# A two-layer decoder kernel: the first shared expert block ahead of the router, and weight splits moved on ScalarE and GpSimd

## The chip, the cores and the metric

The kernel runs on the 8 cores of one Trainium2 chip. Sixteen sequences of 128 tokens are shared out, two to a core; the cores do the same work on different data and exchange nothing. The time is that of the device in microseconds, from start to end of the slowest core.

## What is computed

Six steps, each on a layer norm of the running `x` and added to it. The change lies at the seam of the second and the third, so the third is what matters here:

```python
x = x + _L0_attn_ref(_layernorm(x), ...)     # 16 heads, causal
x = x + _L0_xattn_ref(_layernorm(x), ctx_1024, ...)   # three key resolutions
x = x + _L0_ffn_ref(_layernorm(x), ...)      # experts, below
x = x + _L1_attn_ref(_layernorm(x), ...)     # gated linear attention
x = x + _L1_xattn_ref(_layernorm(x), ctx_1024, ...)
x = x + _L1_ffn_ref(_layernorm(x), ...)      # ternary weights

def _L0_ffn_ref(...):                        # D 256, 704 shared rows, 16 experts of 128, top 2
    shared = silu(x @ shared_w_gate.T) * (x @ shared_w_up.T) @ shared_w_down.T
    shared = shared * sigmoid(x @ shared_gate_w.T)
    probs = softmax(x @ gate_w.T)
    rw, sel = top_k(probs, 2);  rw = rw / rw.sum()
    combine = zeros.at[rows, sel].set(rw)
    g, h = split(einsum('nd,edf->nef', x, w_gate_up))
    return einsum('nef,efd,ne->nd', silu(g) * h, w_down, combine) + shared
```

## The kernel before

Each engine's program is written out by hand as a list of calls, and semaphores tie the lists together; an engine works its list strictly in order. All weights are loaded by SyncE ahead of the stage in question.

The experts are 22 blocks `b`: the shared rows make blocks 0 to 5 (128 rows each, the last 64), the sixteen experts blocks 6 to 21. Both sequences of a core go through a block together (256 columns). A block is `gate_up(b)`: 12 products on TensorE; `e_silu(b)` on ScalarE; `e_hidden(b)` on VectorE, which multiplies SiLU of the gate by the other half and leaves `hh(b)`; and `plain_down(b)` (shared blocks) or `down(b)` on TensorE. TensorE is given `gate_up` two blocks ahead of the down product of a block.

The up products run on operands of the rounded type fp32r. So each operand is split in a rounded high part and a low part, the rest, and three products are summed: high weights by high input, low weights by high input, high weights by low input. For the weights of a block ScalarE makes the high part, `w_high(b)`, and GpSimd the low, `w_low(b)`, in three buffers used in turn (`NW` = 3). `dn_high(e)` and `dn_low(e)` do the same for the down weights of expert `e`. For the input ScalarE makes `e_x_high(t)` and VectorE `e_x_low(t)` from the transposed norm in PSUM, for sequence t = 0, 1; `copy_T(L_E,t)` is a plain copy of it, used by the router alone.

The layer norm of a sequence ahead of the experts is a line over four engines: VectorE's statistics and variance (L1481 to L1485), GpSimd's power −1/2 (`ln`, L412), VectorE's `ln_apply` (L1500) which raises `ln_xn`, TensorE's transposes (`ln_T`, L953). The low part of the input is L1645, the high part L693, the plain copy L576.

The router's products give the logits. VectorE copies them (L1819), takes the maximum (L1709) and the difference (L1711), two comparisons for ranking follow per sequence (L1716, L1717). ScalarE takes two exponentials (L807, L809), and then loads the table of SiLU (L810), ahead of its first `e_silu` (L780). `e_hidden` is L1783, `w_high` L680, `w_low` L483, `dn_low` L488, `gate_up` L1247, `plain_down` L1262. `keep_warm(n)` multiplies the identity by itself n times for nobody; `m_k` and `m_values` (`m_vals` on ScalarE) prepare the fifth step from the context. Line 939 is the helper of all other products, the router's among them.

`w_high(b)` of a buffer's second use waits until the products of its first are done:

```python
if b < NW:
    act.wait_ge(S["x_done"], nth(L_A, T - 1))
else:
    act.wait_ge(S["gu_ps"], b - NW + 1)
```

Of the kernel before, what the change touches and what calls it, by code (L numbers as in the profile page):

```python
# [34 lines left out]
NB = NS + NE  # L35
# [58 lines left out]
def build(nc, A, out):  # L94
    with ExitStack() as ctx:
# [3 lines left out]
        S = {n: ctx.enter_context(nc.semaphore(n)) for n in SEMS}  # L99
# [125 lines left out]
        NU, NW, NDN, NH = 4, 3, 4, 4  # L225
# [43 lines left out]
        L_A, L_X, L_E, L_G, L_M, L_F = range(LAYERS)  # L269
# [6 lines left out]
        def nth(layer, t):  # L276

            return layer * T + t + 1

        def two(ap):  # L280
            return ap.rearrange("p (c t) -> p c t", c=DC)

        def rows_of(b):

            return min(FE, FS - b * FE) if b < NS else FE

        def gate_up_of(b):

            if b < NS:
                return s_gu[:, :, :, b * FE:b * FE + rows_of(b)]  # L290
            return e_gu[:, b - NS].rearrange("p c (g n) -> p g c n", g=2)
# [6 lines left out]
        def half_of(w, b):  # L298

            n = rows_of(b)  # L300
            if n > FE // 2:
                return w[:, :, :, 0:n]
            return w.rearrange("p g c n -> p (g c n)")[:, 0:2 * DC * n].rearrange("p (c g n) -> p g c n", c=DC, g=2)
# [8 lines left out]
        def wait_weights(engine, b):  # L312
            if b < NS:
                engine.wait_ge(S["ld_shared"], 2 * DMA)
            else:
                engine.wait_ge(S[f"ld_e{(b - NS) // 4}"], 2 * DMA)

        def ln_ps(layer, t):
            bank = own(t) if layer == L_X else (6 if layer == L_E else 4) + t
            return PS[:, bank, 0:D]  # L320
# [85 lines left out]
        def _(gp):  # L406

            def ln(layer, t):

                i = nth(layer, t) - 1  # L410
                gp.wait_ge(S["ln_var"], i + 1)
                gp.tensor_tensor(ln_rs[:, i:i + 1], ln_var[:, i:i + 1], mhalf[:, 0:1], ALU.pow)\  # L412
                    .then_inc(S["ln_rstd"], 1)
# [65 lines left out]
            def w_low(b):  # L479

                n = rows_of(b)
                gp.wait_ge(S["w_high"], b + 1)
                gp.tensor_tensor(half_of(wgu_low[b % NW], b), gate_up_of(b),  # L483
                                 half_of(wgu_high[b % NW].bitcast(F32), b), ALU.subtract).then_inc(S["w_low"], 1)

            def dn_low(e):
                gp.wait_ge(S["dn_high"], e + 1)
                gp.tensor_tensor(wdn_low[:, e % NDN], e_dn[:, e, :], wdn_high.bitcast(F32)[:, e % NDN], ALU.subtract)\  # L488
                    .then_inc(S["dn_low"], 1)
# [33 lines left out]
            w_low(0)  # L523
            dn_low(0)
            ln(L_E,0)
            ln(L_E,1)
            w_low(1)
            w_low(2)
            dn_low(1)
            dn_low(2)  # L530
            for b in range(NW, NB):
                w_low(b)
                if 3 <= b - NS < NE - 1:
                    dn_low(b - NS)
# [35 lines left out]
        def _(act):  # L570
            def copy_T(layer, t):
                act.wait_ge(S["ln_T_ps"], nth(layer, t))
                if layer == L_E:

                    act.wait_ge(S["e_xlow"], t + 1)
                act.activation(xnT[:, :, t, :], two(ln_ps(layer, t)), ACT.Copy).then_inc(S["ln_T"], 1)  # L576
# [45 lines left out]
            def m_vals():  # L622
                act.wait_ge(S["m_v_ps"], 1)
                act.activation(m_v.rearrange("p t d -> p (t d)"), PS[:, 2, :], ACT.Copy).then_inc(S["m_v"], 1)
# [33 lines left out]
            def x_ctxT(t):  # L658
                act.wait_ge(S["x_cT_ps"], t + 1)
                act.activation(cxT[:, t], two(PS[:, own(t), 0:D]), ACT.Copy).then_inc(S["x_cT"], 1)  # L660
# [10 lines left out]
            def w_high(b):  # L671

                n = rows_of(b)
                wait_weights(act, b)
# [5 lines that stand above are left out]
                act.activation(half_of(wgu_high[b % NW], b), gate_up_of(b), ACT.Copy).then_inc(S["w_high"], 1)  # L680
# [10 lines left out]
            def e_x_high(t):  # L691
                act.wait_ge(S["ln_T_ps"], nth(L_E, t))
                act.activation(x_high[:, :, t, :], two(ln_ps(L_E, t)), ACT.Copy).then_inc(S["e_xhigh"], 1)  # L693
# [68 lines left out]
            w_high(0)  # L762
            x_ctxT(1)
            e_x_high(0)
            copy_T(L_E,0)
            m_k()
            e_x_high(1)
            copy_T(L_E,1)
            w_high(1)
            w_high(2)  # L770
            m_vals()


            def e_silu(b):
# [37 lines left out]
            for b in range(NB):  # L812
                e_silu(b)
                if 3 <= b + 2 - NS < NE - 1:
                    dn_high(b + 2 - NS)
                if not plain(b):
                    e_hidden_high(b)
                if b + NW < NB:
                    w_high(b + NW)
                if 1 <= b <= 4:  # L820
                    next(preparing)
# [114 lines left out]
        def _(pe):  # L936
# [5 lines left out]
            def keep_warm(n, bank=0, operand=ident):  # L942


                for _ in range(n):
                    pe.matmul(PS[:, bank, 0:P], operand, operand, start=True, stop=True)  # L946
# [277 lines left out]
            x_out(1)  # L1224
            m_values()
            ln_T(L_E,1)
            keep_warm(6)


            def gate_up(b):  # L1230
                n = rows_of(b)
                pe.wait_ge(S["w_low"], b + 1)
                if b == 0:
                    pe.wait_ge(S["e_xhigh"], T)
                if b >= NU:
                    pe.wait_ge(S["hh"], b - NU + 1)
                elif b == 2:
                    pe.wait_ge(S["m_v"], 1)
                halves = ((wgu_high, x_high), (wgu_low, x_high), (wgu_high, x_low))
                steps = [(w, x, c) for w, x in halves for c in range(DC)]  # L1240

                for g in range(2) if n > FE // 2 else (slice(0, 2),):
                    for i, (w, x, c) in enumerate(steps):
                        if b == 0 and x is x_low and c == 0:
                            pe.wait_ge(S["e_xlow"], T)
                        ps = PS[0:n, b % NU, g * D:(g + 1) * D] if n > FE // 2 else PS[0:2 * n, b % NU, 0:T * P]
                        m = pe.matmul(ps, half_of(w[b % NW], b)[:, g, c, :], x[:, c, :, :].rearrange("p t k -> p (t k)"),  # L1247
                                      start=(i == 0), stop=(i == len(steps) - 1))
                m.then_inc(S["gu_ps"], 1)
# [27 lines left out]
                m.then_inc(S["d_ps"], 1)  # L1277


            pe.wait_ge(S["ln_T"], nth(L_E, T - 1))  # L1280
            pe.wait_ge(S["ld_router"], DMA)
            pe.wait_ge(S["m_k"], 1)
# [1 line left out]
                m = product(PS[:, 4, t * (NE + 1):(t + 1) * (NE + 1)], lambda c: xnT[:, c, t, :],  # L1284
                            lambda c: gwT[:, c, :])
            m.then_inc(S["r_ps"], 1)
            gate_up(0)
            gate_up(1)
            for b in range(NB):
                if b + 2 < NB:  # L1290
# [808 lines left out]
```

## Time and profile before

| | us |
|---|---|
| median of 3 runs | 171.85 |
| lowest and highest | 170.7 and 172.57 |
| the profiled execution | 173.22 |
| span of its slowest core (core 5) | 171.3 |
| spans of all cores | 168.4 to 171.3 |

The profile follows the slowest core through one execution. A span runs from the first to the last instruction of a core; the rest of the execution's time lies around it. In the lists that follow, times are counted from the start of the span. PEld is TensorE's weight load, which overlaps its products; a product of two f32 operands makes two records, one of fp32r operands makes one.

### The profile page before, as it was taken

The page shows a single profiled execution, that of the slowest core. Times are in us where ns is not written, and L with a number is a line of the kernel's source. Part 1 is how long each engine was busy: PE and PEld are TensorE (multiplying, and loading weights), DVE is VectorE, ACT ScalarE, POOL GpSimd, SP SyncE. Part 2 cuts the span into 40 slices and gives each one's busy share as a digit, 9 for nine tenths or more (in the row PEclk, how much of TensorE's full clock was granted, in tenths as well). Part 3 has the DMA queues.
Part 4 walks back from the last instruction along what each step waited for, and adds up shares of the span by engine and source line. Part 5 has one row for each costly group of instructions (what it writes and reads, how often), then busy time and mean ns, then how long its engine had stood idle before and what let it go on. Part 6 is the DMA issues. An engine that isn't in the chain of part 4 may idle for free.

```text
span 171.3 us, 3360 instructions; the slowest of 8 cores (168.4 to 171.3 us)
## 1 busy us (share of the span) xinstructions
PE 162.0 (95%) x1134; PEld 142.4 (83%) x1134; DVE 114.5 (67%) x349; ACT 94.2 (55%) x243; POOL 81.8 (48%) x116
## 2 busy tenths in 40 slices
PE   7999999997999999989999999999998999999873
PEld 7987898866588799869999899999995868898652
DVE  3537470848587795542798588888787479757671
ACT  2013594253589977237954677777541658263320
POOL 4305500394346471515966889999902013024541
PEclk9999987998589999999999999999999999999999
DMA  4999999999600087000000000000000000000001
GB/s 132 194 290 299 328 332 328 321 317 337 218 36 2 4 230 278 4 0 0 0 4 0 2 0 4 0 0 4 2 0 0 2 4 0 0 0 0 4 0 61
DMA packets 4240, 16.00 MB, mean 93 GB/s; under 512 B 1120, under 2 KB 1536, under 8 KB 3200
## 3 DMA queue, kind: packets, MB, share of 16 engines
q1 hardware_dynamic: 3936, 15.72, 29.3%
q8 instruction: 9, 0.15, 0.3%
q10 hardware_dynamic: 288, 0.07, 0.2%
q14 instruction: 7, 0.06, 0.1%
HBM read 15.53 MB, written 0.26 MB: 92 GB/s over the span
## 4 chain that ended last, share of the span: by engine, by line
PE 86%; DVE 6%; ACT 3%; issue 2%; POOL 1%; DVEq 0%; POOLq 0%; ACTq 0%
PE PS L939 20%; PE PS L1247 18%; PE PS L1126 7%; PE PS L1275 6%; PE PS L946 4%; PE PS L1008 4%; PE PS L1106 4%; PE PS L1262 4%; PE PS L1087 3%; PE PS L999 2%; PE PS L953 2%; PE PS L1354 2%; ACT on_chip_xnT L576 1%; PE PS L990 1%; PE PS L1363 1%
## 5 line engine op out<-in xcount | busy, mean ns | idle before, releaser
L1247 PE MATMUL PS<-on_chip_halves 128*128 128x256 f32 x258 | 35.3, 287 | 0.0
L1247 PEld LDWEIGHTS PS<-on_chip_halves 128*128 128x128 f32 x258 | 32.7, 192 | 0.6 <-issue 0.3
L483 POOL TENSOR_TENSOR on_chip_halves<-on_chip_e_gu,on_chip_halves 128x512 fp32r<-128x512 f32 x16 | 21.9, 1371 | 4.9 <-ACT on_chip_halves L680 3.8
L412 POOL TENSOR_TENSOR on_chip_ln_rs<-on_chip_ln_varsb,on_chip_mhalf 128x1 f32<-128x1 f32 x12 | 6.7, 556 | 28.5 <-DVE on_chip_ln_varsb L1485 27.4
L576 ACT ACTIVATE on_chip_xnT<-PS 128x256 f32<-128x256 f32 x12 | 4.6, 384 | 20.3 <-PE PS L953 17.3
L1795 DVE SCALAR_TENSOR_TENSOR on_chip_X<-PS,on_chip_comb_sb,on_chip_X 128x256 f32<-128x256 f32 x34 | 15.0, 477 | 0.5 <-PE PS L1262 0.2
L1783 DVE TENSOR_TENSOR on_chip_work<-PS,on_chip_work 128x256 f32<-128x256 f32 (+1 forms) x22 | 9.3, 422 | 7.9 <-ACT on_chip_work L780 7.9
L1275 PE MATMUL PS<-on_chip_halves 128*128 128x256 f32 x90 | 13.1, 283 | 0.0
L780 ACT ACTIVATE on_chip_work<-PS 128x256 f32<-128x256 f32 (+1 forms) x22 | 8.4, 383 | 7.9 <-PE PS L1247 6.3
L1275 PEld LDWEIGHTS PS<-on_chip_halves 128*128 128x128 f32 x90 | 11.8, 192 | 0.0
L488 POOL TENSOR_TENSOR on_chip_halves<-on_chip_e_dn,on_chip_halves 128x256 fp32r<-128x256 f32 x15 | 11.1, 741 | 0.5 <-ACT on_chip_halves L689 0.5
L483 POOL TENSOR_TENSOR on_chip_halves<-on_chip_s_gu,on_chip_halves 128x512 fp32r<-128x512 f32 (+1 forms) x6 | 7.6, 1285 | 7.6 <-ACT on_chip_halves L680 7.6
L637 ACT ACTIVATE on_chip_work<-PS,on_chip_x_bias_sb 128x128 f32<-128x128 f32 x32 | 9.2, 382 | 3.2 <-DVE on_chip_x_bias_sb L1606 3.2
L1787 DVE TENSOR_TENSOR on_chip_halves<-on_chip_work,on_chip_halves 128x256 fp32r<-128x256 f32 x15 | 10.0, 668 | 0.5 <-ACT on_chip_halves L786 0.5
L655 ACT ACTIVATE on_chip_work<-PS 128x512 f32<-128x512 f32 (+1 forms) x16 | 8.5, 561 | 2.9 <-PE PS L1106 2.9
L1106 PEld LDWEIGHTS PS<-on_chip_const,on_chip_work 128*128 128x128 f32 x56 | 7.1, 158 | 3.4 <-issue 3.2
L680 ACT ACTIVATE on_chip_halves<-on_chip_e_gu 128x512 fp32r<-128x512 f32 x16 | 9.9, 619 | 0.0
L476 POOL TENSOR_TENSOR on_chip_work<-on_chip_work,on_chip_mx 128x256 f32<-128x256 f32 (+1 forms) x16 | 7.8, 512 | 3.7 <-DVE on_chip_mx L1596 3.7
L1522 DVE CUSTOM_DVE_ANT_0 on_chip_work<-PS,on_chip_nA 128x128 f32<-128x128 f32 x32 | 7.2, 288 | 3.5 <-PE PS L990 3.5
L1106 PE MATMUL PS<-on_chip_const,on_chip_work 128*128 128x128 f32 x56 | 9.2, 292 | 0.0
L946 PE MATMUL PS<-on_chip_xq 128*128 128x128 f32 x40 | 7.8, 381 | 1.0 <-POOL on_chip_mhalf L425 1.0
L689 ACT ACTIVATE on_chip_halves<-on_chip_e_dn 128x256 fp32r<-128x256 f32 x15 | 6.3, 418 | 4.4 <-PE PS L1275 4.4
(210 smaller groups left out, 388.1 us busy)
## 6 DMA issues: line engine op xcount, KB each, us to landing
on_chip_e_gu<-e_gu SPq DMA_DIRECT2D x4, 1024.0 KB, 26.0
on_chip_e_dn<-e_dn SPq DMA_DIRECT2D x4, 512.0 KB, 28.9
on_chip_s_gu<-s_gu SPq DMA_DIRECT2D x1, 1408.0 KB, 18.1
on_chip_aw<-aw SPq DMA_DIRECT2D x2, 512.0 KB, 7.3
on_chip_xw<-xw SPq DMA_DIRECT2D x1, 1024.0 KB, 12.1
on_chip_mw<-mw SPq DMA_DIRECT2D x1, 1024.0 KB, 15.5
on_chip_late<-l_vg SPq DMA_DIRECT2D x1, 1024.0 KB, 7.9
on_chip_s_dn<-s_dn SPq DMA_DIRECT2D x1, 768.0 KB, 20.6
```

The lines of the kernel that those rows point to most:

```text
L483: gp.tensor_tensor(half_of(wgu_low[b % NW], b), gate_up_of(b), half_of(wgu_high[b % NW].bitcast(F32), b), ALU.subtract).then_inc(S["w_low" ...
L488: gp.tensor_tensor(wdn_low[:, e % NDN], e_dn[:, e, :], wdn_high.bitcast(F32)[:, e % NDN], ALU.subtract)\
L680: act.activation(half_of(wgu_high[b % NW], b), gate_up_of(b), ACT.Copy).then_inc(S["w_high"], 1)
L939: m = pe.matmul(ps, lhsT(c), rhs(c), start=(c == 0), stop=(c == chunks - 1))
L946: pe.matmul(PS[:, bank, 0:P], operand, operand, start=True, stop=True)
L1106: k = pe.transpose(PS[:, bank, i * P:(i + 1) * P], probs, ident)
L1126: k = pe.matmul(PS[:, bank, o:o + VW * max(1, 2 * level)], pT2[:, m % 4, i * P:(i + 1) * P], values, start=True, stop=True)
L1247: m = pe.matmul(ps, half_of(w[b % NW], b)[:, g, c, :], x[:, c, :, :].rearrange("p t k -> p (t k)"), start=(i == 0), stop=(i == len(steps) ...
L1275: m = pe.matmul(down_sum(b, t), h[:, b % NW, t * P:(t + 1) * P], w[:, e % NDN], start=(i == 0), stop=(i == len(halves) - 1))
L1783: dv.tensor_tensor(hh[0:n, b % NH, :], ups, sg[up, b % NU, :], ALU.mult).then_inc(S["hh"], 1)
L1787: dv.tensor_tensor(hh_low[:, b % NW, :], hh[:, b % NH, :], hh_high.bitcast(F32)[:, b % NW, :], ALU.subtract).then_inc(S["hh_low"], 1)
L1795: return dv.scalar_tensor_tensor(out=X[:, t], in0=ps, scalar=comb[:, t, w:w + 1], in1=X[:, t], op0=ALU.mult, op1=ALU.add)
```

## The change

On TensorE `gate_up(0)` stands ahead of the router's products, and `keep_warm` in front of both is called with 2 in place of 6. On ScalarE `w_high(1)` and `w_high(2)` stand behind `e_x_high(0)`, and `w_high(3)` behind `m_vals`, so that the loop over blocks no longer issues it at b = 0. On GpSimd `w_low(1)` stands between the two powers, `w_low(2)` behind a wait for the normalised input of sequence 1, and `w_low(3)` ahead of `dn_low(2)`. No operation is added or taken away but for the warming products.

```diff
             dn_low(0)
             ln(L_E,0)
+            w_low(1)
             ln(L_E,1)
-            w_low(1)
+            gp.wait_ge(S["ln_xn"], nth(L_E, 1))
             w_low(2)
             dn_low(1)
+            w_low(3)
             dn_low(2)
-            for b in range(NW, NB):
+            for b in range(NW + 1, NB):
                 w_low(b)
...
             e_x_high(0)
+            w_high(1)
+            w_high(2)
             copy_T(L_E,0)
             m_k()
             e_x_high(1)
             copy_T(L_E,1)
-            w_high(1)
-            w_high(2)
             m_vals()
+            w_high(3)
...
-                if b + NW < NB:
+                if b and b + NW < NB:
                     w_high(b + NW)
...
             ln_T(L_E,1)
-            keep_warm(6)
+            keep_warm(2)
...
+            gate_up(0)
             pe.wait_ge(S["ln_T"], nth(L_E, T - 1))
             pe.wait_ge(S["ld_router"], DMA)
             pe.wait_ge(S["m_k"], 1)
...
             m.then_inc(S["r_ps"], 1)
-            gate_up(0)
             gate_up(1)
```

How the lists of instructions stand, first TensorE around the router, before. `on_chip_gwT` are the router's weights, `on_chip_halves` the split operands of `gate_up`, `on_chip_s_dn` the shared down weights.

```order
L953 MATMUL PS<-on_chip_const,on_chip_xn 128x128 x2
L946 MATMUL PS<-on_chip_const 128x128 x6
L939 MATMUL PS<-on_chip_gwT,on_chip_xnT 128x17 x4
L1247 MATMUL PS<-on_chip_halves 128x256 x36
L1262 MATMUL PS<-on_chip_s_dn,on_chip_work 128x256 x2
```

The same place on TensorE now (the line numbers are three higher).

```order
L956 MATMUL PS<-on_chip_const,on_chip_xn 128x128 x2
L949 MATMUL PS<-on_chip_const 128x128 x2
L1250 MATMUL PS<-on_chip_halves 128x256 x12
L942 MATMUL PS<-on_chip_gwT,on_chip_xnT 128x17 x4
L1250 MATMUL PS<-on_chip_halves 128x256 x24
L1265 MATMUL PS<-on_chip_s_dn,on_chip_work 128x256 x2
```

Twelve of the 36 products moved ahead of the router's four, and four of the six warming products are gone.

GpSimd from the first weight split on, before. `on_chip_s_gu` are the shared up weights, `on_chip_e_dn` the experts' down weights, `on_chip_ln_rs` the norm's factor.

```order
L483 TENSOR_TENSOR on_chip_halves<-on_chip_s_gu,on_chip_halves 128x512
L488 TENSOR_TENSOR on_chip_halves<-on_chip_e_dn,on_chip_halves 128x256
L412 TENSOR_TENSOR on_chip_ln_rs<-on_chip_ln_varsb,on_chip_mhalf 128x1 x2
L483 TENSOR_TENSOR on_chip_halves<-on_chip_s_gu,on_chip_halves 128x512 x2
L488 TENSOR_TENSOR on_chip_halves<-on_chip_e_dn,on_chip_halves 128x256 x2
L483 TENSOR_TENSOR on_chip_halves<-on_chip_s_gu,on_chip_halves 128x512 x2
```

GpSimd now, from the same instruction on.

```order
L483 TENSOR_TENSOR on_chip_halves<-on_chip_s_gu,on_chip_halves 128x512
L488 TENSOR_TENSOR on_chip_halves<-on_chip_e_dn,on_chip_halves 128x256
L412 TENSOR_TENSOR on_chip_ln_rs<-on_chip_ln_varsb,on_chip_mhalf 128x1
L483 TENSOR_TENSOR on_chip_halves<-on_chip_s_gu,on_chip_halves 128x512
L412 TENSOR_TENSOR on_chip_ln_rs<-on_chip_ln_varsb,on_chip_mhalf 128x1
L483 TENSOR_TENSOR on_chip_halves<-on_chip_s_gu,on_chip_halves 128x512
L488 TENSOR_TENSOR on_chip_halves<-on_chip_e_dn,on_chip_halves 128x256
L483 TENSOR_TENSOR on_chip_halves<-on_chip_s_gu,on_chip_halves 128x512
L488 TENSOR_TENSOR on_chip_halves<-on_chip_e_dn,on_chip_halves 128x256
```

`w_low(1)` moved between the two powers, and `w_low(3)`, the last L483 here, ahead of `dn_low(2)`.

ScalarE between the first high part of the input and the table load, before.

```order
L693 ACTIVATE on_chip_halves<-PS 128x2x128
L576 ACTIVATE on_chip_xnT<-PS 128x2x128
L680 ACTIVATE on_chip_halves<-on_chip_s_gu 128x512 x2
L624 ACTIVATE on_chip_m_v_sb<-PS 128x512
L807 ACTIVATE on_chip_comb_sb<-on_chip_lg 128x2
L809 ACTIVATE on_chip_lg_exp<-on_chip_lg_exp 128x32
L810 ACT_TABLE_LOAD
```

ScalarE now.

```order
L682 ACTIVATE on_chip_halves<-on_chip_s_gu 128x512 x2
L578 ACTIVATE on_chip_xnT<-PS 128x2x128
L631 ACTIVATE on_chip_mkT<-PS,on_chip_cols 128x256 x2
L695 ACTIVATE on_chip_halves<-PS 128x2x128
L578 ACTIVATE on_chip_xnT<-PS 128x2x128
L626 ACTIVATE on_chip_m_v_sb<-PS 128x512
L682 ACTIVATE on_chip_halves<-on_chip_s_gu 128x512
L810 ACTIVATE on_chip_comb_sb<-on_chip_lg 128x2
L812 ACTIVATE on_chip_lg_exp<-on_chip_lg_exp 128x32
L813 ACT_TABLE_LOAD
```

Two splits (L680, now L682) moved ahead of the first copy, and a third, `w_high(3)`, from behind the first SiLU to ahead of the first exponential.

## Rows read from the trace of the kernel before

**Rows 1.** The head of the page.

```profile
span 171.3 us, 3360 instructions; the slowest of 8 cores (168.4 to 171.3 us)
```

**Rows 2.** The chain that ended last, in order of time: start us, us, what.

```profile
75.34 0.17 DVE on_chip_ln_varsb L1485
...
75.58 0.56 POOL on_chip_ln_rs L412
...
76.16 0.42 DVE on_chip_xn L1500
...
77.10 0.39 ACT on_chip_halves L693
...
77.52 0.43 DVE on_chip_halves L1645
...
78.04 0.39 ACT on_chip_xnT L576
...
78.47 1.06 PE PS L939 x8
79.54 4.41 PE PS L1247 x36
```

**Rows 3.** TensorE's weight loads in order of time: start us, us, what.

```profile
79.36 4.38 PEld L1247 LDWEIGHTS PS<-on_chip_halves 128*128 128x128 f32 x36
83.67 0.31 PEld L1262 LDWEIGHTS PS<-on_chip_s_dn,on_chip_work 128*128 128x128 f32 x2
```

**Rows 4.** Groups by line, whole span: duration ns min/median/max, first and last start us.

```profile
L1247 PE MATMUL PS<-on_chip_halves x258: 277/283/469, 79.4 to 125.4; 128*128 128x256 f32 x129
...
L1783 DVE TENSOR_TENSOR on_chip_work<-PS,on_chip_work x22: 409/424/428, 82.3 to 126.2; 128x256 f32<-128x256 f32 x21, 64x256 f32<-64x256 f32 x1
...
L1787 DVE TENSOR_TENSOR on_chip_halves<-on_chip_work,on_chip_halves x15: 415/759/760, 94.2 to 125.1; 128x256 fp32r<-128x256 f32 x15
...
L1746 DVE TENSOR_TENSOR on_chip_comb_sb<-on_chip_comb_sb,on_chip_wsum x1: 193/193/193, 93.1 to 93.1; 128x32 f32<-128x32 f32 x1
...
L483 POOL TENSOR_TENSOR on_chip_halves<-on_chip_s_gu,on_chip_halves x6: 916/1288/1477, 69.6 to 85.8; 128x512 fp32r<-128x512 f32 x5, 128x256 fp32r<-128x256 f32 x1
...
L680 ACT ACTIVATE on_chip_halves<-on_chip_s_gu x6: 423/622/632, 68.9 to 84.4; 128x512 fp32r<-128x512 f32 x5, 128x256 fp32r<-128x256 f32 x1
```

**Rows 5.** Two stretches: busy time of each engine, then granted clock, DMA share, GB/s.

```profile
76.00:80.00 4.00, 3.31 (x27) 3.12 (x28) 1.21 (x4) 3.38 (x9) 1.11 (x2) 1.00 0.00 0
136.00:171.00 35.00, 30.58 (x200) 24.83 (x200) 23.91 (x74) 14.39 (x33) 9.83 (x15) 1.00 0.03 8
```

**Rows 6.** ScalarE in order of time; in brackets its idle time before, and its releaser.

```profile
73.02 0.38 ACT L693 ACTIVATE on_chip_halves<-PS 128x256 fp32r<-128x256 f32 x1
75.92 0.38 ACT L576 ACTIVATE on_chip_xnT<-PS 128x256 f32<-128x256 f32 x1 [2.52 <-DVE on_chip_halves L1645]
...
78.32 1.14 ACT L680 ACTIVATE on_chip_halves<-on_chip_s_gu 128x512 fp32r<-128x512 f32 x2
...
80.63 1.28 ACT L810 ACT_TABLE_LOAD   x1
81.92 0.39 ACT L780 ACTIVATE on_chip_work<-PS 128x256 f32<-128x256 f32 x1
```

**Rows 7.** GpSimd in order of time, `w_low(1)` and `w_low(2)`.

```profile
79.02 1.28 POOL L483 TENSOR_TENSOR on_chip_halves<-on_chip_s_gu,on_chip_halves 128x512 fp32r<-128x512 f32 x1 [2.89 <-ACT on_chip_halves L680]
...
80.25 1.29 POOL L483 TENSOR_TENSOR on_chip_halves<-on_chip_s_gu,on_chip_halves 128x512 fp32r<-128x512 f32 x1
```

**Rows 8.** VectorE in order of time, from the logits to the second comparison.

```profile
79.58 0.19 DVE L1819 COPY on_chip_lg<-PS 128x34 f32<-128x34 f32 x1 [1.63 <-PE PS L939]
...
80.02 0.32 DVE L1711 TENSOR_TENSOR on_chip_lg_exp<-on_chip_lg,on_chip_l 128x32 f32<-128x32 f32 x1
82.34 0.43 DVE L1783 TENSOR_TENSOR on_chip_work<-PS,on_chip_work 128x256 f32<-128x256 f32 x1 [1.99 <-ACT on_chip_work L780]
...
83.15 1.51 DVE L1717 TENSOR_TENSOR on_chip_work<-on_chip_lg 128x256 f32<-128x256 f32 x1
```

## The prediction

> **What bounds the kernel now.** I read the head of the page, then the chain that ended last, then the four engines' instructions in order of time between 73 and 86 us. The profiled core ran 171.3 us [rows 1]; TensorE holds nearly the whole chain. Its one long excursion near the change is the layer norm of the second sequence in front of the experts: VectorE's variance to 75.49, GpSimd's power 75.58, VectorE's `xn` 76.16, TensorE's transposes, ScalarE's high part `e_x_high(1)` 77.10, VectorE's low part 77.52, ScalarE's plain copy 78.04, the router's products 78.47, and from 79.54 on 36 products of the first three shared blocks without a gap [rows 2]. Behind those stands `plain_down(0)`, whose weight load is issued at 83.67 [rows 3]; from there on TensorE goes block by block. So what the change is worth is read at that one place: **when can the first down product be issued**, against 83.67.
>
> The first three blocks do not need the router, and half of block 0 does not even need the low part. `gate_up(0)` waits for the high part alone, which ends at 77.49 [rows 2].
>
> **The change part by part.**
>
> *Block 0 ahead of the router.* `gate_up(0)` can be issued at 77.52 in place of after a router issued at 78.47: TensorE gains 78.47 − 77.52 = 0.95 us, if nothing else holds it. Its 12 products are issued 4.38/36 = 0.122 us apart [rows 3]. The first four use `x_high`: 4 × 0.122 = 0.49, so the fifth is due at 78.01, and the low part it waits for ends at 77.95 [rows 2]: no stall. The last is issued at 77.52 + 11 × 0.122 and lasts 0.28 [rows 4], done at 79.14. The router goes out at 77.52 + 12 × 0.122 = 78.98, its operand `copy_T(1)` being there since 78.43 [rows 2], so it is **0.51 us later** than before. Blocks 1 and 2 follow, and the same products are through 0.95 us early, at 82.72.
>
> *Fewer warming products.* Two calls in place of six, each two products of 128 columns. The six filled the wait for the copy; four of them now would stand ahead of block 0. TensorE stays at the granted clock of 1.00, its 2.4 GHz level, in this stretch and in the last 35 us, where it is idle 4.42 us in all [rows 5]. I price the clock at nothing.
>
> *ScalarE.* `w_high(1)` and `w_high(2)` took 1.14 us together behind the second copy [rows 6]. They move behind `e_x_high(0)`, which begins at 73.02, into the 2.52 us for which ScalarE is idle ahead of the copy of 75.92 [rows 6]: done by about 74.5, and that copy still waits for VectorE. Free. `m_vals` follows the second copy directly. `w_high(3)`, formerly behind the first SiLU, comes behind `m_vals` and waits for block 0 to be done (its buffer): 79.18, and 0.62 for itself [rows 4], so 79.80. Logits are not there before 80.28, so nothing on ScalarE is delayed.
>
> *GpSimd.* `w_low(1)` can start when `w_high(1)` is done (from 73.3, as these calls overlap by 2 × 0.62 − 1.14 = 0.10, to 73.92; say at 73.97) and takes 1.28 [rows 7]: over at 75.25. The power for sequence 1 behind it starts at 75.58, so 0.33 us is left. VectorE's operations beside it read one operand from SBUF and the other from PSUM, or one only. The gate product with PSUM never exceeded 428 ns while GpSimd worked beside it, but the low part with two operands in SBUF takes 415 ns at the least and 759 mostly [rows 4]. So this cover holds. The added wait for `ln_xn` holds `w_low(2)` until 76.58; behind it in GpSimd's queue stand `dn_low(1)`, `w_low(3)`, `dn_low(2)`. `w_low(2)` then ends at 77.9, well before block 2 is issued at 81.4. The wait costs nothing, and leaves the `xn` of 76.16 alone.
>
> *What is late next.* The first down product needs `hh(0)`, and that needs the SiLU table, which ScalarE loads only behind the router's softmax. Before: logits copied at 79.58, their difference with the maximum 80.02 to 80.34 [rows 8], exponential, table 80.63 for 1.28, SiLU 81.92 [rows 6], product 82.34 to 82.77 [rows 8]. That was 0.90 us ahead of 83.67, hidden behind the 36 products. Now the whole line begins 0.51 us later while TensorE is 0.95 us earlier: 82.77 + 0.51 = 83.28 against 82.72. This cover is gone.
>
> *The port.* The difference, 128 × 32 with both operands in SBUF, lasted 0.32 us; a like one with GpSimd idle lasts 0.193 [rows 4]. GpSimd ran a subtraction from 79.02 to 80.30 [rows 7], and the difference ended 0.04 us behind it: it waited for GpSimd. Now it is due at 80.02 + 0.51 = 80.53. `w_low(3)` starts at 79.80 + 0.07 = 79.87 (the lag from `w_high(1)`, 78.94, to 79.02 is of that size) and ends at 79.87 + 1.28 = 81.15. With the same 0.04 the difference ends at 81.19, **0.85 us later** than 80.34. Then `hh(0)` ends at 82.77 + 0.85 = 83.62 and the down product goes out 0.04 later (the chain's usual hand-over, 78.43 to 78.47, [rows 2]), at 83.66. Before it was 83.67: the net of the head start is 0.01 us.
>
> The Trainium skill, page "SBUF — State Buffer", section "Who interferes with whom", has the pair shared by VectorE and GpSimd as an exclusive lock, kept for the whole instruction. By that rule alone the difference would start only at 81.15 and end at 81.34, and the sum would come out 0.15 us later than mine; the row, in which it ended 0.04 behind the subtraction, decides for me.
>
> *The table.* The row gives 1.28 us and the SiLU 0.01 behind it [rows 6]. The Trainium skill, page "ScalarE: Activation LUTs", section "What ACT_TABLE_LOAD costs", adds a drain and comes to about 2.66 us. By that the down product would go out 1.38 us later than I say; the trace disagrees.
>
> *Behind the first down product.* The next one is due two weight loads of 0.31 and 12 products later, at 83.66 + 0.62 + 1.46 = 85.74 [rows 3], and wants `hh(1)`. On VectorE `e_hidden(0)` starts at 83.19, then two comparisons, then `e_hidden(1)`. The second comparison lasted 1.51 us beside GpSimd [rows 8]. Now `w_low(4)` can't start before about 84.1 (SiLU from 82.77, two of 0.39, `w_high(4)` of 0.62). If the comparisons cost 0.43 each like the products around them, `hh(1)` is there at 83.19 + 4 × 0.43 = 84.91, on time; if one takes 1.51 again, at 85.99, which is 0.25 late. GpSimd comes later than before, so I take the first and keep the second in the range.
>
> **Sum.** 0.00 us: −0.95 (head start) + 0.56 (softmax line, 83.28 against 82.72) + 0.34 (port, 81.19 against 80.85) + 0.04 (issue) comes to −0.01. The profiled execution took 173.22 us, 1.92 more than its span; it would stay at 173.21. The median of the three runs is 171.85, so I forecast **171.8 us**.
>
> **The rivals.** *A. The port is free.* Another order of arrivals, or a difference that slips in ahead, would end at 80.53 + 0.19 = 80.72, 0.38 later than before: `hh(0)` at 83.15, the down product at 83.19, a gain of 0.48 us, 171.4. Against it: `w_low(3)` is 0.66 us ahead. For it: the start of `w_low(3)` hangs on two hand-overs not seen in this trace. Chance 0.20.
>
> *B. The whole head start is kept*, 0.95 us, 170.9. It wants `hh(0)` by 82.68, that is a softmax line 0.6 us shorter than its rows. I see nothing that would do that. Chance 0.07.
>
> *C. Slower: GpSimd holds the port longer.* The place is the same difference. From 0.01 us more than 1.28 on, each 0.1 us of `w_low(3)` is 0.1 us of the kernel. The subtraction's shared-weight rows go up to 1.477 [rows 4]; that gives +0.19. A difference that could start only when the subtraction had ended would last its 0.193 from 81.15 on, to 81.34: 0.15 more. Together +0.33 with the 0.01 taken off, 172.2. The Trainium skill's lock, above, is this second part. Speaking for it, the margin is nil; against it, the long ones were those beside VectorE's 256-element comparisons, and the two rows at the place are 1.28 and 1.29 [rows 7]. Chance 0.21.
>
> That the order would not come about is no rival: the lists of instructions show block 0 ahead of the router, and the three engines' queues changed as the diff reads. My forecast, within 0.1 us of nothing, gets 0.50; 0.02 is left for what I don't see.
>
> **How the numbers follow.** All cases lie between −0.95 and +0.33 us, 0.6% and 0.2%. A measurement of this kernel can tell about 1% from no change, 1.7 us; single runs lie 1.87 us apart. So the range is that spread moved by the cases: 170.70 − 0.48 = 170.2 and 172.57 + 0.15 = 172.7. Within 1%: 0.93; faster by over 1%: 0.04 (case B and a lucky draw); slower by over 1%: 0.03.
>
> **What would show it.** Block 0's products start at 77.5 with the router 1.5 us behind, counted so that `e_x_high(1)` ends at 77.49. TensorE idles about 0.9 us ahead of its first down product, which it did not before, and that idle is ended by VectorE's `hh(0)`. The difference (L1711) takes about 0.66 us and ends with `w_low(3)`; were it 0.19, A is right. `xn` of sequence 1 stays at 0.42 us, and the power starts as soon behind the variance as before; if not, the cover of `w_low(1)` was too thin. From `plain_down(0)` to the end the kernel takes what it took. I would be wrong by more than the range if the wait on `hh(0)` lowered TensorE's clock, or if the layer norm's line lengthened under the new neighbours.

## The result, and the profile after

Over 22 executions of each kernel the changed one had a median of 173.44 us, the one before 172.94 us. The ratio is 1.0072, 95% interval [1.0037, 1.0106]: slower, by about 1.2 us. Left out of every ratio are executions in which a die ran at a much lower clock (three of the kernel before and four of the changed one here, all above 190 us, and about half in the last set of experiments, which is why its intervals are wide), and those more than 1.5% above the fastest of the same kernel. My forecast was 171.8 us and no change, my range ended at 172.7. Both the ratio and the time lie outside.

The limit of 1.5% seems to have made a good part of this ratio. The fastest execution of the kernel before, 170.58 us, puts it at 173.14 us, and eight of the other 18 below 190 us lie above it; the fastest of the changed kernel, 171.73 us, puts it at 174.31 us, and none of the other 17 does. Without those eight the means are 171.71 and 172.99 us, a ratio of 1.0075. With them they are 172.41 and 172.99 us, a ratio of 1.0034: a difference of 0.58 us, with a standard error of 0.29. Which executions were left out is not on record for the kernel before, so this is worked out from the times.

The trace accounts for 0.25 us, a fifth of the 1.2 us and less than half of the 0.58. I measure the stage from the start of the second sequence's residual sum (L1630 before, L1633 after) to the first weight load of the first shared down product (L1262, L1265). It took 9.52 us on each core before and 9.77 us on each core after, to within 0.01; from there to the end both took 87.6 us.

TensorE after, in order of time (start us, us, instruction, and in brackets the idle time before it):

```profile
76.18 0.61 PE L949 MATMUL PS<-on_chip_const 128*128 128x128 f32 x4
76.91 1.67 PE L1250 MATMUL PS<-on_chip_halves 128*128 128x256 f32 x12
78.42 0.96 PE L942 MATMUL PS<-on_chip_gwT,on_chip_xnT 128*128 128x17 f32 x8
79.23 3.10 PE L1250 MATMUL PS<-on_chip_halves 128*128 128x256 f32 x24
83.20 1.13 PE L1265 MATMUL PS<-on_chip_s_dn,on_chip_work 128*128 128x256 f32 x4 [0.87 <-DVE on_chip_work L1786]
```

Block 0 stands ahead of the router, and the products of blocks 1 and 2 end where the head start puts them. Then comes an idle 0.87 us that [rows 3] did not have, ended by VectorE's `hh(0)`. VectorE after, from the residual sum to `hh(1)`:

```profile
73.43 0.48 DVE L1633 SCALAR_TENSOR_TENSOR on_chip_X<-PS,on_chip_cols,on_chip_X 128x256 f32<-128x256 f32 x1 [1.66 <-PE PS L942]
...
75.44 0.41 DVE L1503 TENSOR_SCALAR on_chip_xn<-on_chip_X,on_chip_ln_mv,on_chip_ln_rs 128x256 f32<-128x256 f32 x1 [0.33 <-POOL on_chip_ln_rs L412]
...
79.42 0.19 DVE L1822 COPY on_chip_lg<-PS 128x34 f32<-128x34 f32 x1 [2.19 <-PE PS L942]
79.64 0.18 DVE L1712 TENSOR_REDUCE on_chip_l<-on_chip_lg 128x2 f32<-128x32 f32 x1
79.86 0.86 DVE L1714 TENSOR_TENSOR on_chip_lg_exp<-on_chip_lg,on_chip_l 128x32 f32<-128x32 f32 x1
82.72 0.43 DVE L1786 TENSOR_TENSOR on_chip_work<-PS,on_chip_work 128x256 f32<-128x256 f32 x1 [1.99 <-ACT on_chip_work L783]
83.06 0.41 DVE L1719 TENSOR_TENSOR on_chip_work<-on_chip_lg 128x256 f32<-128x256 f32 x1
83.39 0.42 DVE L1720 TENSOR_TENSOR on_chip_work<-on_chip_lg 128x256 f32<-128x256 f32 x1
83.73 0.42 DVE L1786 TENSOR_TENSOR on_chip_work<-PS,on_chip_work 128x256 f32<-128x256 f32 x1
```

The softmax difference (L1711 before, L1714 after) lasts 0.86 us where [rows 8] had 0.32, and the comparison that took 1.51 there takes 0.42. The reason stands in GpSimd's list after:

```profile
73.28 1.28 POOL L483 TENSOR_TENSOR on_chip_halves<-on_chip_s_gu,on_chip_halves 128x512 fp32r<-128x512 f32 x1 [1.96 <-ACT on_chip_halves L682]
74.86 0.55 POOL L412 TENSOR_TENSOR on_chip_ln_rs<-on_chip_ln_varsb,on_chip_mhalf 128x1 f32<-128x1 f32 x1 [0.30 <-DVE on_chip_ln_varsb L1488]
75.93 1.27 POOL L483 TENSOR_TENSOR on_chip_halves<-on_chip_s_gu,on_chip_halves 128x512 fp32r<-128x512 f32 x1 [0.53 <-DVE on_chip_xn L1503]
...
79.39 1.30 POOL L483 TENSOR_TENSOR on_chip_halves<-on_chip_s_gu,on_chip_halves 128x512 fp32r<-128x512 f32 x1 [1.49 <-ACT on_chip_halves L682]
```

`w_low(3)` runs from 79.39 to 80.69, and the difference, due at 79.86, ends at 80.72. Behind it come, on ScalarE, the exponential, the table load and the SiLU, as in [rows 6]:

```profile
78.68 0.63 ACT L682 ACTIVATE on_chip_halves<-on_chip_s_gu 128x512 fp32r<-128x512 f32 x1 [0.49 <-PE PS L1250]
...
80.76 0.23 ACT L812 ACTIVATE on_chip_lg_exp<-on_chip_lg_exp 128x32 f32<-128x32 f32 x1 [0.91 <-DVE on_chip_lg_exp L1714]
81.01 1.28 ACT L813 ACT_TABLE_LOAD   x1
82.30 0.66 ACT L783 ACTIVATE on_chip_work<-PS 128x256 f32<-128x256 f32 x2
```

The granted clock stayed at 1.00 (2.4 GHz) over the wait and to the end, as in [rows 5] (stretches after: busy times, clock, DMA):

```profile
80.00:84.00 4.00, 3.13 (x25) 2.85 (x23) 2.01 (x5) 3.21 (x7) 1.82 (x3) 1.00 0.00 0
136.00:171.00 35.00, 30.09 (x197) 24.33 (x196) 23.42 (x73) 13.89 (x32) 9.85 (x15) 1.00 0.03 8
```

So two things wanted an answer: what makes the 0.25 us in the stage, and whether the other 1 us of the ratio is anywhere in the kernel.

### The profile page after: what moved, and what is told of

It is laid out like the page before. It is cut to its first block, busy times and chain, and to the rows that moved or that the text cites. A ratio compares the mean times of both kernels' runs of the same rounds, so it can differ in the third digit from the quotient of the medians.

```text
span 170.8 us, 3345 instructions; the slowest of 8 cores (168.0 to 170.8 us)
## 1 busy us (share of the span) xinstructions
PE 159.8 (94%) x1126; PEld 140.0 (82%) x1126; DVE 113.2 (66%) x349; ACT 94.3 (55%) x243; POOL 81.7 (48%) x116
## 4 chain that ended last, share of the span: by engine, by line
PE 79%; DVE 6%; DMA 4%; ACT 4%; issue 3%; POOL 2%; SPq 0%; DVEq 0%; POOLq 0%; ACTq 0%
PE PS L942 20%; PE PS L1250 17%; PE PS L1129 7%; PE PS L1278 6%; DMA on_chip_aw<-aw 4%; PE PS L1109 4%; PE PS L1011 4%; PE PS L1265 4%; PE PS L1090 3%; PE PS L1002 2%; PE PS L956 2%; PE PS L1357 2%; PE PS L993 1%; PE PS L1366 1%; ACT on_chip_xnT L578 1%
## 5 line engine op out<-in xcount | busy, mean ns | idle before, releaser
L483 POOL TENSOR_TENSOR on_chip_halves<-on_chip_e_gu,on_chip_halves 128x512 fp32r<-128x512 f32 x16 | 21.9, 1370 | 5.3 <-ACT on_chip_halves L682 4.2
L483 POOL TENSOR_TENSOR on_chip_halves<-on_chip_s_gu,on_chip_halves 128x512 fp32r<-128x512 f32 (+1 forms) x6 | 7.4, 1236 | 10.8 <-ACT on_chip_halves L682 10.3
L682 ACT ACTIVATE on_chip_halves<-on_chip_e_gu 128x512 fp32r<-128x512 f32 x16 | 9.9, 620 | 0.0
L1129 PE MATMUL PS<-on_chip_vx,on_chip_work 128*128 128x17 f32 x64 | 8.6, 248 | 0.0
```

The costliest lines, as they stand in the source:

```text
L1129: k = pe.matmul(PS[:, bank, o:o + VW * max(1, 2 * level)], pT2[:, m % 4, i * P:(i + 1) * P], values, start=True, stop=True)
```

## The experiments

All stage figures below are from the profile of each kernel, equal on its cores within 0.02 us unless said otherwise. "Rest" is the time from the first down product to the end, a mean over the cores, which agree within 0.1 us unless said otherwise. `split3_back` ran twice, and `memset_there`, `wait_pad1` and `wait_pad4` once, for their profiles; they have no ratio.

**The two kernels again.** `null_before` is the kernel before, `again_after` and `third_after` the changed one, on two chips.

> The kernel before, unchanged, for the spans of all its cores over many executions. In the two profiles the stage from the start of the second sequence's residual sum (x_add(1)) to the first shared down product took 9.52 us on every core before and 9.77 after, and the rest 87.6 in both. Theory P (all of the change's effect is that stage, +0.25 us; what lies between this and the measured +0.7% is the draw of clock dips on the slowest core ahead of the stage): ratio 1.000, core spans of about 168.4 to 171.3, on average 0.25 us below those of the changed kernel. Theory Q (the change also costs about 1 us ahead of the stage or outside the span): core spans, or the time outside the slowest span, about 1 us lower than the changed kernel's.

> The changed kernel once more, on the same chip as the kernel before. Theory P: ratio near 1.0015 (0.25 of 171.9), with core spans 0.25 us above those of the unchanged kernel on average. Theory Q: the ratio comes out near 1.007 again and the core spans stand about 1 us higher.

> The changed kernel a third time, for the disputed 1 us: the first comparison gave 1.0072 [1.0037, 1.0106], the second 0.9983 [0.9955, 1.0012]. Theory P (0.25 us in the stage and nothing else): the mean over all cores' spans stands 0.1 to 0.4 us above that of the kernel before, the ratio comes out within 0.4% of 1.0015, and the time outside the slowest span is the same 1.9 us in both. Theory Q (1 us more elsewhere, on some chips): core spans or the time outside them stand about 1 us higher.

| | ratio | stage | rest | mean span of all cores | the same of the kernel before beside it |
|---|---|---|---|---|---|
| `null_before` | 1.0000 [0.9965, 1.0035] | 9.52 | 87.60 | 169.43 | 169.37 |
| `again_after` | 0.9983 [0.9955, 1.0012] | 9.77 | 87.59 | 169.47 | 169.37 |
| `third_after` | 1.0003 [0.9961, 1.0044] | 9.77 | 87.57 | 169.34 | 169.38 |

The stage repeats to the hundredth. The ratio of 1.0072 doesn't: the intervals of both repeats lie below 1.0072, and that of `again_after` lies wholly below the first interval too. The mean span of all cores is a steadier measure than the time, since the time is that of one core, the slowest of eight, and about 1.9 us outside its span. Those spans differ by 2.8 us within one execution, and the granted clock goes with them. These are the spans of four cores of the changed kernel in its profiled execution:

```profile
core 0: 170.2 us, clock 0.979
core 1: 168.7 us, clock 0.990
core 2: 168.0 us, clock 0.990
core 3: 170.8 us, clock 0.980
```

All of that spread lies ahead of the stage. The second residual sum starts between 70.64 and 73.43 us on the eight cores, and from there to the end they agree within 0.04 us. Core 3 had a granted clock of 0.83 in the mean between 20 and 30 us and again between 40 and 50 us, core 1 only between 40 and 50 us; up to 160 us both had 1.00 from 50 us on.

The changed kernel's own level was the same in all three comparisons: means of 172.99, 173.12 and 173.10 us, now with those above the 1.5% limit and below 190 us. The kernel before had 172.41 in the first and 173.12 and 173.33 in the repeats. What was unusual in the first comparison was the kernel before, 0.7 to 0.9 us below its later level, and its core spans weren't kept there but for the profile. The changed kernel's mean core span there was 169.17 us, no higher than any in the table. So theory Q (1 us more in the changed kernel) has nothing for it. The reading that fits is that a low draw of the kernel before, and the limit that its one execution at 170.58 us pulled down, made the gap of 1 us; it is worked out from the times, and no run tested it.

Theory P is borne out in the stage and not in the spans. Its 0.25 us should have shown in the mean span, and `third_after` was expected to be 0.1 to 0.4 us up; measured were +0.10 and −0.04 us, each with a standard error of 0.11. What varies ahead of the stage hides it, so that the whole kernel was slower by 0.25 us is not shown; that the stage was, is.

**GpSimd waits for the softmax difference.** Only GpSimd's list is touched:

```diff
             dn_low(1)
-            w_low(3)
             dn_low(2)
+            gp.wait_ge(S["shift_l"], 1)
+            w_low(3)
```

> The changed kernel, but GpSimd does the second down weights' low part first and then waits for the softmax difference before it starts the low part of block 3. Theory P with the port: the difference takes 0.19 us in place of 0.86, so the first shared down product comes 0.67 us earlier than in the changed kernel, 9.10 us behind the start of x_add(1), 0.42 us ahead of the kernel before; ratio 0.9975. Rival (the difference is long for another reason, such as waiting for its own input): it stays at about 0.86 and the stage at 9.77.

Ratio 0.9950 [0.9920, 0.9980]; stage 9.10, rest 87.60. VectorE of this kernel:

```profile
74.14 0.48 DVE L1634 SCALAR_TENSOR_TENSOR on_chip_X<-PS,on_chip_cols,on_chip_X 128x256 f32<-128x256 f32 x1 [1.66 <-PE PS L943]
...
80.58 0.19 DVE L1715 TENSOR_TENSOR on_chip_lg_exp<-on_chip_lg,on_chip_l 128x32 f32<-128x32 f32 x1
```

0.19 in place of 0.86 us, and the 0.67 us arrive in full at the down product, as expected. A second time, on another chip and with few executions:

> The kernel in which GpSimd waits for the softmax difference, once more. Its stage was 9.10 us and its rest 87.6 on all cores; 0.42 us less than before, 0.67 less than the changed kernel: ratio 0.9975, within 0.3%.

Ratio 0.9953 [0.9888, 1.0017]. The profiled execution had two cores with a clock of 0.81, whose stage was 9.50 and 9.49; on the other six it was 9.09 to 9.10 again.

**The same place filled with writes.** Is it GpSimd at work that holds up the difference, or GpSimd reading? On top of `wait_shift`:

```diff
             dn_low(2)
+            gp.wait_ge(S["w_high"], 4)
+            gp.memset(part(5120, 512), 0.0).then_inc(S["filled"], 1)
+            gp.memset(part(8448, 640), 0.0).then_inc(S["filled"], 1)
+            gp.memset(part(7168, 256), 0.0).then_inc(S["filled"], 1)
             gp.wait_ge(S["shift_l"], 1)
             w_low(3)
```

> The kernel that waits for the softmax difference, with three memsets of 1408 elements in all put on GpSimd from the moment at which the changed kernel started the low part of block 3: GpSimd is busy while the difference runs, but reads nothing from SBUF. If only reads of GpSimd hold up a VectorE operation with two SBUF operands, the difference takes 0.19 us, although it starts inside a memset. If any GpSimd operation does, it takes over 0.5 us. The low part of block 3 then starts at about 7.4 us and ends at 8.7, before block 3 is due, so nothing else moves: stage 9.1 or, by the second theory, about 9.5 or more.

GpSimd, and then VectorE, of this kernel:

```profile
79.47 0.53 POOL L533 MEMSET on_chip_work<- 128x512 f32 x1 [0.77 <-ACT on_chip_halves L687]
79.93 0.63 POOL L534 MEMSET on_chip_work<- 128x640 f32 x1
80.50 0.31 POOL L535 MEMSET on_chip_work<- 128x256 f32 x1
```

```profile
79.97 0.19 DVE L1719 TENSOR_TENSOR on_chip_lg_exp<-on_chip_lg,on_chip_l 128x32 f32<-128x32 f32 x1
```

The difference runs in the middle of the second memset and takes its 0.19 us; stage 9.10, rest 87.61. So GpSimd's writes alone don't hold it up; what the subtraction does beside them is read, and I take the hold to come from its reads. The Trainium skill says the same, page "SBUF — State Buffer", section "Who interferes with whom": a VectorE instruction with two SBUF inputs contends with a GpSimd instruction that reads SBUF, not with one that only writes it.

**TensorE's part alone.** The kernel before with these edits, all splits in their old places:

```diff
-            keep_warm(6)
+            keep_warm(2)
...
+            gate_up(0)
             pe.wait_ge(S["ln_T"], nth(L_E, T - 1))
...
-            gate_up(0)
             gate_up(1)
```

> The kernel before with TensorE's part alone: block 0 ahead of the router, two warming calls, all weight splits in their old places. Theory P: the softmax difference, due 6.44 us behind x_add(1), waits for the low part of block 2 on GpSimd and ends at about 7.44; the first down product then comes at 9.91 us (before 9.52). The high part of block 3 stays behind the first SiLU, so its low part ends at 11.7, about 1.0 us after block 3 is due: the rest takes 88.6 in place of 87.6. In all +1.4 us, ratio 1.008. Rival (the early splits are of no account, TensorE's head start shows): stage 9.1 or less, ratio below 1.

Ratio 1.0062 [1.0012, 1.0111]; stage 9.91, rest 88.31 in the mean: 88.2 on six cores, and 88.6 and 88.7 on the other two, whose granted clock was 0.93 in the mean between 140 and 150 us, far behind the stage, where core 0 had 1.00. I had expected 88.6: block 3 starts 1.46 us behind the down product where the changed kernel has 0.78, so it waited 0.68 us and not 1.0. TensorE:

```profile
78.52 3.12 PE L1247 MATMUL PS<-on_chip_halves 128*128 128x256 f32 x24 [0.24 <-POOL on_chip_halves L483]
82.23 1.13 PE L1262 MATMUL PS<-on_chip_s_dn,on_chip_work 128*128 128x256 f32 x4 [0.59 <-DVE on_chip_work L1783]
83.69 1.69 PE L1247 MATMUL PS<-on_chip_halves 128*128 128x256 f32 x12 [0.33 <-POOL on_chip_halves L483]
```

and its softmax difference, 1.00 us long, from 6.44 us behind the start of the residual sum at 72.33:

```profile
78.77 1.00 DVE L1711 TENSOR_TENSOR on_chip_lg_exp<-on_chip_lg,on_chip_l 128x32 f32<-128x32 f32 x1
```

Block 0 ahead of the router is a loss by itself: three waits appear that [rows 2] did not have. The early splits remove two of them.

**Block 3's split back in its place.** The changed kernel, with `w_high(3)` again behind the first SiLU and `w_low(3)` behind `dn_low(2)`:

```diff
             m_vals()
-            w_high(3)
...
-                if b and b + NW < NB:
+                if b + NW < NB:
...
-            w_low(3)
             dn_low(2)
-            for b in range(NW + 1, NB):
+            for b in range(NW, NB):
```

> The changed kernel with block 3's high and low part back in their old places, the high part behind the first SiLU and the low part behind the two low parts of down weights. Theory P: GpSimd is idle when the difference comes, which takes 0.19 us, and the first down product comes at 9.10 us; but the low part of block 3 ends at 10.5 to 10.7, and block 3, due at 9.87, waits 0.6 to 0.8 us for it: the rest takes 88.2 to 88.4. In all about what the changed kernel takes, 97.35 us from x_add(1) on, give or take 0.15. Rival (the first down product is bound by something other than the port): 9.77 again.

Stage 9.10, rest 88.2 on six cores, together 97.3 as against 97.36 in the changed kernel; the same two cores had a clock of 0.94 there and a rest of 88.6. TensorE of this kernel:

```profile
80.74 1.13 PE L1263 MATMUL PS<-on_chip_s_dn,on_chip_work 128*128 128x256 f32 x4 [0.20 <-DVE on_chip_work L1784]
82.20 1.70 PE L1248 MATMUL PS<-on_chip_halves 128*128 128x256 f32 x12 [0.33 <-POOL on_chip_halves L483]
```

The down product comes early and block 3 starts 1.46 us behind it, where the changed kernel has 0.78 (83.20 to 83.98). An early `w_low(3)` is needed; only the moment at which it ran was wrong, as `wait_shift` has both.

**The router inside block 0.** On top of `wait_shift`, the router's products stand behind 8 of block 0's 12, where `copy_T(1)` is just there, and VectorE makes the high part of block 3 behind the difference:

```diff
+                        if b == 0 and g == 1 and i == 2:
+                            router()
...
+            dv.wait_ge(S["gu_ps"], 1)
+            dv.wait_ge(S["w_high"], 3)
+            dv.tensor_copy(half_of(wgu_high[0], 3), gate_up_of(3)).then_inc(S["w_high"], 1)
...
+                    act.wait_ge(S["w_high"], b)
```

> Like the kernel with the wait, but the router's products stand inside block 0, behind 8 of its 12 products, where its input is just ready; and VectorE, idle there, makes the high part of block 3 behind the softmax difference. The router then starts as early as in the kernel before and TensorE still has its head start. Theory P: the difference starts 5.9 to 6.0 us behind x_add(1) and takes 0.19, and the first down product is bound by TensorE itself, at 8.7 to 8.8 us, 0.75 us ahead of the kernel before; ratio 0.9955. Rival (the first down product is bound by something that neither moves): it stays at 9.1 or more.

Ratio 0.9962 [0.9934, 0.9990]; stage 8.63 (8.7 to 8.8 expected), bound by TensorE alone, no wait ahead of the down product; but rest 88.03 (87.9 to 88.2), which I had not foreseen, and so no better in time than `wait_shift`. The lead is kept up to the last sum of `X`. From its end to the end of the span this kernel takes 2.58 us (median of the cores), and all others so far 2.15 to 2.20 (medians). In its trace, an 8 KB fetch of instructions starts 0.6 us behind the last sum. It overlaps the transfers of the last store, which begin 0.8 to 0.9 us behind the sum and end 1.6 to 1.9 us behind it, where the others' end at 1.4. In the others the corresponding fetch lies 3.2 to 3.6 us behind, past the end of the span. The queue of these fetches within the span, first of this kernel and then of `wait_shift`:

```profile
q14 instruction: 8, 0.07, 0.1%
```

```profile
q14 instruction: 7, 0.06, 0.1%
```

To test that, VectorE's list was made shorter by waits that repeat earlier ones, with nothing else changed:

```diff
-                dv.wait_ge(S["a_s_ps"], t + 1)
-                dv.wait_ge(S["masks"], 4)
+                if g == 0:
+                    dv.wait_ge(S["a_s_ps"], t + 1)
+                    dv.wait_ge(S["masks"], 4)
```

> The kernel with the router inside block 0 kept its stage at 8.63 us and its lead of 0.89 us up to the last sum, and then took 2.57 us from the last sum to the end where all others took 2.16; in its trace an 8 KB fetch of instructions stands within the last store, in the others behind the end. VectorE's list was longer by the cast and its waits. Here VectorE's list is made shorter by waits that repeat earlier ones in a_lowest. If the late fetch is the cause, the end comes 2.16 us behind the last sum again: stage 8.63, rest 87.6, ratio 0.995. If something else in that kernel is (its earlier store, the router's place), the 2.57 stay.

Stage 8.63, rest 87.59; from the last sum to the end 2.15 to 2.16 us on every core, the fetch 4.0 us behind the last sum. VectorE's last sum and the span of this kernel (170.4 − 167.78 − 0.48 = 2.14):

```profile
167.78 0.48 DVE L1977 SCALAR_TENSOR_TENSOR on_chip_X<-PS,on_chip_ln_rs,on_chip_X 128x256 f32<-128x256 f32 x1 [1.40 <-PE PS L943]
```

```profile
span 170.4 us, 3340 instructions; the slowest of 8 cores (167.2 to 170.4 us)
```

The same of `split_router` (170.3 − 167.24 − 0.48 = 2.58):

```profile
167.24 0.48 DVE L1976 SCALAR_TENSOR_TENSOR on_chip_X<-PS,on_chip_ln_rs,on_chip_X 128x256 f32<-128x256 f32 x1 [1.40 <-PE PS L943]
```

```profile
span 170.3 us, 3346 instructions; the slowest of 8 cores (167.8 to 170.3 us)
```

It is the fastest of all kernels here from the residual sum to the end, 0.9 us under the kernel before, and its mean core span was 168.53 against 169.44 beside it. Its ratio, 0.9976 [0.9925, 1.0026], rests on only three executions and can't tell the two kernels apart.

And the other way, `wait_shift` with one and with four small memsets more in VectorE's list:

```diff
+            for i in range(1):      # 4 in wait_pad4
+                dv.memset(f_stat[32 * i:32 * i + 32, 3:4], 0.0)
             norm(L_A)
```

> The kernel that waits for the softmax difference, and one small memset (32 x 1) more in VectorE's list near the start: nothing but the length of that list changes. If the length moves the last fetch of instructions into the store, the time from the last sum to the end goes from 2.16 to about 2.57 us here or with four more; if the length is of no account it stays at 2.16 in both.

> As wait_pad1, with four such memsets. With the fetch as the cause, the time from the last sum to the end is about 2.57 us if the fetch falls within the store, and 2.16 if it now falls ahead of it; otherwise 2.16 whatever the list.

With one, the fetch starts 1.4 to 1.6 us behind the last sum, just as the store's transfers end (at 1.40 to 1.43 us, where the others' end at 1.38 to 1.43), and the time to the end is 2.19 to 2.43 us, median 2.30. With four, it lies 1.3 us ahead of the last sum, and the time is 2.15 on five cores and 2.20, 2.30 and 2.35 on the other three. So the length of the list moves the fetch: that is shown. That a fetch across the store's transfers makes them late is shown by `split_router` against `split_lean` alone. The 2.57 that I had named for a fetch within the store came in neither padded kernel, and 2.30 with one memset is hardly clear of the 2.20 to 2.35 that single cores take with four, or of the 2.25 in kernels whose fetch is past the end. What makes these smaller delays stays open.

## Why the prediction was wrong, point by point

Two things failed. In the stage it was the port: the time at which `w_low(3)` starts, and so when the softmax difference gets through, was put 0.23 us too early, and a forecast of 0.00 became 0.25 us slower. In the time it was the centre and the width of the range, taken from three executions.

- **Head start and block 0**: right. Block 0 starts as soon as the high part is there, without a stall for the low part, and the router's products stand 1.5 us behind. On TensorE a small term was off: block 0 started 0.15 us behind `e_x_high(1)` where I had 0.03, and its last result was there 5.15 us behind the residual sum's start, where 79.14 − 74.14 = 5.00 was predicted.
- **Softmax line later by 0.51**: measured 0.55 (the difference starts 6.43 us behind the residual sum, before 5.88).
- **Early splits on ScalarE and GpSimd, the wait for `ln_xn`, the layer norm's line**: right. `w_low(1)` left 0.30 us ahead of the power (0.33 predicted), and `xn` stayed at 0.41. The clock too.
- **The port: this is the step that failed, by its size.** "`w_low(3)` starts at 79.80 + 0.07 = 79.87" means 5.73 us behind the residual sum; it started at 79.39 − 73.43 = 5.96. Block 0 was done 0.15 later than I had it, the hand-over to ScalarE took 0.10 in place of 0.04, and the split and the hand-over to GpSimd were 0.01 longer each: 0.23 in all. The hold ended later by as much: the difference took 0.86 us where I had 0.66, and ended 7.29 us behind the residual sum, 7.05 predicted. In terms of the sum, the port cost 0.54 and not 0.34, and the softmax line 0.55 and not 0.51. That was all of the forecast's error in the stage: 0.25 measured, 0.00 forecast. The mechanism was right: the difference ends 0.05 us behind GpSimd's subtraction on every core of the six profiles in which it was held (the rows, rounded, give 0.03 to 0.04), and `wait_shift`, `memset_there` and `pe_only` came out at 9.10, 9.10 and 9.91 as worked out from it.
- **Behind the first down product**: right. Both comparisons get through, `hh(1)` is on time, the rest takes 87.6.
- **Rivals.** C named the right place with the wrong cause. The subtraction was not longer (1.30), but later; and the difference did not start only when the subtraction had ended, which would have put its end 0.19 behind and not 0.05. With 0.25 the price was within C's +0.33. I put both on an account where the margin was 0.01 us, and gave the sum of three hand-overs not in the trace no width of its own. The answer "about nothing" was a balance of +0.94 and −0.95, and should have had C and the forecast as one case.
- **The range** did not hold 173.44, nor 1.0072 × 171.85 = 173.09. It stood on three executions with a median of 171.85; the kernel before had a median of 172.94 over 22, and 173.2 to 173.4 in the repeats. A centre from three executions of a time that is the largest of eight draws needed about 1 us of its own. With that the range would have reached 173.7. The upper edge was also moved by only 0.15, half of rival C, where C as a whole was +0.33; but 172.9 would not have held it either. The other part, the 1 us that the ratio of the first comparison has over the stage's 0.25, did not come back. The plain means leave 0.33 us of it, about one standard error.

## What to carry to other kernels

When a step is pulled ahead on the busy engine, follow the side line that was pushed back by it (here: router, softmax, table, SiLU) and ask which GpSimd instruction now meets each of its VectorE operations with two SBUF inputs: a single wait that lets a 0.19 us operation go ahead of a 1.3 us one was worth more (0.67 us) than the whole reordering. Where a forecast is a small difference of large terms, the hand-overs decide it, and the range must show that. Judge half a microsecond by a stage that repeats to 0.01 us on eight cores, not by the slowest core's time. And look at which executions a ratio leaves out: a limit that hangs on the single fastest one can cut one kernel's times and not the other's.

## What the runs showed of the hardware that I had not expected

- GpSimd's writes do not hold up a VectorE operation with both inputs in SBUF: 0.19 us within a memset, against 0.86 and 1.00 us beside a subtraction.
- The length of an engine's instruction list can cost time at its very end: with a fetch of instructions across the transfers of the last store it took 2.58 us from the last sum to the end, and 2.16 with a shorter list and the fetch past the end.
- Spans of the eight cores in one profiled execution differ by 1.1 to 3.4 us with the granted clock (0.97 to 0.99), though their work is the same. In the changed kernel the whole difference arose in the first 73 us; core 3, 2.1 us slower than core 1, had one fall of the granted clock more.
